# A two-layer graph-attention kernel: a small DRAM table, raw rows in the lanes, sorting in pairs and a paced gather queue

### What does this kernel compute?

```python
h = relu(layernorm(x))                                  # x: 4096 x 512
# layer 0: graph attention, 8 heads of 64, adj is 0/1 with about 8 ones in a row
hp = einsum('nd,hdf->hnf', h, W)
e = leaky_relu(f_src[:, :, None] + f_dst[:, None, :], 0.2)   # f_* = hp times the two halves of a
att = softmax(where(adj > 0, e, -9e15))
x = x + elu(att @ hp)
# layer 1: attention over given keys x2 and values v, same mask
h = relu(layernorm(x))
attn = softmax(where(adj > 0, q_of(h) @ keys.T / 8, -9e15))
x = x + attn @ v
```

### What was edited?

- The DRAM table holds 18 floats per node: 16 scores, the negated mean and the reciprocal deviation. The normalised rows are no longer stored.
- A gather for a lane therefore comes in two parts: 18 floats from the table, and the raw row of x (512 floats). VectorE or ScalarE then subtracts the mean and clips at zero ("rectify"); the reciprocal deviation goes into the attention weights. The node stage does the same: it clips x minus its mean, and the deviation enters in the scores and in the matmul that sums all rows.
- Tiles are sorted two at a time: 0 and 1 by the end of the node stage, 2 and 3 in pass 0.
- The lanes have two buffers. The chunks of x are no longer held back by a store, and more of them are loaded ahead; the adjacency tiles, the value sums, the masks and the gathers have new places and orders.
- Every gather now waits until the gather two before it has landed, whatever its kind. There are 116 gathers (40 of the table, 36 of lanes, 4 of own rows, 36 of keys and values) in place of 80.

```diff
+PAIR = 2
...
-HROW = D + 2 * H
+TROW = 2 * H + 2
...
 KR = 14
 XA_SLOT, WT_SLOT = 6, 4
-IN_XL = 32
-AHEAD = 3
...
+VB = 3
+NV = -(-NT // VB)
+AHEAD, SMALL_AHEAD = 2, 2
+CHUNKS_STORED = ((0, 4), (4, 7), (7, 8))
...
+def kv_before(n):
+
+    if n < KR:
+        return None
+    if n < KR + GS:
+        return n - KR
+    return None if n < 3 * GS else n - 2 * GS
+
...
-        xl = sb("xl", [P, GS, HROW])
-        xl_flat = xl[:].rearrange("p g c -> p (g c)")
+        xl = sb("xl", [P, GS, D])
+        xl_slots = xl[:].rearrange("p g d -> p (g d)")
+        lanes = [xl[:], slots[:, 0:GS * D].rearrange("p (g d) -> p g d", g=GS)]
+        va = slots[:, GS * D:(GS + VB) * D].rearrange("p (b d) -> p b d", b=VB)
...
+        def on_vector(s):
+
+            return () if s == 0 else (0, 2, 4, 6, 8)
+
+        def on_scalar(s):
+
+            return tuple(range(GS)) if s == 0 else (1, 3, 5, 7)
+
...
+                def sum_h(q):
+                    pe.wait_ge(x_rstd, q + 1)
+                    for j in range(CH):
+                        t = q * CH + j
                         for c in range(ND):
-                            last = pe.matmul(acc[c * 32:(c + 1) * 32, 0:P], share32[:], tile[:, c * P:(c + 1) * P],
-                                             start=first and t == 0, stop=last_one and t == CH - 1,
+                            last = pe.matmul(acc[c * 32:(c + 1) * 32, 0:P], sco[:, t, 2 * H + 1:TROW].to_broadcast((P, 32)),
+                                             xa[:, q % XA, j, c * P:(c + 1) * P], start=t == 0, stop=t == NT - 1,
                                              tile_position=(0, c * 32), skip_group_check=True)
-                    last.then_inc(signal, 1)
-
...
                 def load_x(q):
                     if q >= XA:
                         sp.wait_ge(x_used, q - XA + 1)
-                        sp.wait_ge(h_out[q - XA], 16)
                     sp.dma_start(xa[:, q % XA], x_t[:, q * CH:(q + 1) * CH, :]).then_inc(x_in[q % XA], 16)
 
...
+                def load_v(v):
+                    tiles = value_tiles(v)
+                    if v == 0:
+                        sp.wait_ge(done["wa"], 1)
+                    else:
+                        sp.wait_ge(va_used, v)
+                    sp.dma_start(va[:, 0:len(tiles), :], kv_t[:, tiles[0]:tiles[-1] + 1, 1, :]).then_inc(va_in, 16)
+
+                def store_table(first, end_chunk):
+                    sp.wait_ge(scores_kept, end_chunk)
+                    sp.dma_start(htab_t[:, first * CH:end_chunk * CH, :], sco[:, first * CH:end_chunk * CH, :]
                                  ).then_inc(score_out, 16)
 
...
+                def pace(small=False):
+
+                    if small and len(landed) >= SMALL_AHEAD:
+                        pool.wait_ge(*landed[-SMALL_AHEAD])
+                    elif len(landed) >= AHEAD:
+                        pool.wait_ge(*landed[-AHEAD])
+
...
+                def gather_lanes(s, g):
+                    if s >= 2:
+                        pool.wait_ge(agg_done, (s - 2) * GS + g + 1)
+                    pace()
+                    pool.indirect_dma_start(lanes[s % 2][:, g, :], None, x, bass.IndirectOffsetOnAxis(idx[:, s, g:g + 1], 0)
+                                            ).then_inc(lanes_in[s % 2][g], 16)
+                    landed.append((lanes_in[s % 2][g], 16 * (s // 2 + 1)))
+
+                def gather_table(s):
+                    for g in range(GS):
+                        pace(small=s > 0)
+                        pool.indirect_dma_start(sl[:, s, g, :], None, htab, bass.IndirectOffsetOnAxis(idx[:, s, g:g + 1], 0)
+                                                ).then_inc(table_in[g], 16)
+                        landed.append((table_in[g], 16 * (s + 1)))
+                    pace(small=s > 0)
+                    pool.indirect_dma_start(sl[:, s, GS, :], None, htab, bass.IndirectOffsetOnAxis(node_in[:, s:s + 1], 0)
+                                            ).then_inc(table_in[GS], 16)
+                    landed.append((table_in[GS], 16 * (s + 1)))
+
+                def gather_kv(n):
+                    before = kv_before(n)
+                    if before is not None:
+                        s, at = divmod(before, GS)
+                        pool.wait_ge(sums_done, s * NTRIO + at // TRIO + 1)
                     elif n >= KR:
-                        before, at = divmod(n - KR, GS)
-                        pool.wait_ge(sums_done, before * NTRIO + at // TRIO + 1)
-                    if n >= AHEAD:
-                        pool.wait_ge(*kv_landed(n - AHEAD))
-                    pool.indirect_dma_start(kv_rows(n), None, kv, bass.IndirectOffsetOnAxis(idx[:, s, g:g + 1], 0)
+                        pool.wait_ge(agg_done, (RT - 1) * GS)
+                    pace()
+                    pool.indirect_dma_start(kv_rows(n), None, kv,
+                                            bass.IndirectOffsetOnAxis(idx[:, n // GS, n % GS:n % GS + 1], 0)
                                             ).then_inc(kv_landed(n)[0], 16)
+                    landed.append(kv_landed(n))
 
                 def store(s):
                     pool.wait_ge(y_done, s + 1)
                     pool.indirect_dma_start(out, bass.IndirectOffsetOnAxis(row_in[:, s:s + 1], 0), xs[:, s, :], None
                                             ).then_inc(y_out, 16)
 
+                pool.wait_ge(rows_ready, 2)
                 gather_rows(0)
+                gather_rows(1)
                 pool.wait_ge(idx_done, 1)
-                for q in range(NCHUNK):
-                    pool.wait_ge(h_out[q], 16)
-                pool.wait_ge(score_out, 16 * NCHUNK)
-                gather_own(0)
+                pool.wait_ge(score_out, 16 * len(CHUNKS_STORED))
+                gather_table(0)
                 for g in range(GS):
-                    gather_h(0, g)
-                gather_rows(1)
+                    gather_lanes(0, g)
+                pool.wait_ge(mask_done, 2)
+                pool.wait_ge(done["wa"], 1)
+                gather_table(1)
+                for g in range(GS):
+                    gather_lanes(1, g)
+                pool.wait_ge(x_used, NCHUNK)
+                for n in (6, 7, 8):
+                    gather_kv(n)
+                pool.wait_ge(mask_done, RT)
+                pool.wait_ge(scanned, RT)
+                for n in range(6):
+                    gather_kv(n)
                 pool.wait_ge(idx_done, 2)
-                pool.wait_ge(x_used, NCHUNK)
-                pool.wait_ge(done["wa"], 1)
-                pool.wait_ge(mask_done, 2)
-                for p in range(RT - 1):
-                    s = p + 1
-                    if p:
-                        gather_rows(s)
-                        pool.wait_ge(idx_done, s + 1)
-                    gather_own(s)
-                    for g in range(GS):
-                        gather_h(s, g)
-                    for n in ((range(KR), (), range(KR, KR + GS))[p]):
-                        gather_kv(n // GS, n % GS)
-                for n in range(KR + GS, RT * GS):
-                    gather_kv(n // GS, n % GS)
+                gather_table(2)
+                for g in range(GS):
+                    gather_lanes(2, g)
+                gather_rows(2)
+                gather_rows(3)
+                gather_table(3)
+                for n in range(GS, KR):
+                    gather_kv(n)
+                for g in range(GS):
+                    gather_lanes(3, g)
+                for n in range(KR, RT * GS):
+                    gather_kv(n)
                 for s in range(RT):
                     store(s)
...
+                    own = slice(r * PAIR, (r + 1) * PAIR)
+                    link(dve.tensor_scalar(has[:], found[:, own, 0:S], 0.0, None, ALU.is_gt))
+                    dve.tensor_copy(keyi[:], found[:, own, 0:S])
+                    link(dve.reduce_sum(count[:, own], has[:], AX.X))
+                    dve.tensor_tensor(hot[:], const("degs")[:, None, :].to_broadcast((P, PAIR, NDEG)),
+                                      count[:, own, None].to_broadcast((P, PAIR, NDEG)), ALU.is_equal).then_inc(hot_done, 1)
...
-                    dve.wait_ge(x_rstd, q + 1)
-                    dve.scalar_tensor_tensor(nbx[:, part], mvx[:, part, 0], -1.0, rstdx[:, part], ALU.mult, ALU.mult
-                                             ).then_inc(x_nb, 1)
+                    dve.tensor_scalar(sco[:, part, 2 * H], mvx[:, part, 0], -1.0, None, ALU.mult).then_inc(x_mean, 1)
 
                 def keep_scores(q):
                     dve.wait_ge(strips, 2 * q + 2)
-                    tb.read(dve.tensor_copy(sco[:, q * CH:(q + 1) * CH, :],
-                                            tb.bank(("np", q))[:, 0:CH * 2 * H].rearrange("p (t c) -> p t c", t=CH)),
+                    part = slice(q * CH, (q + 1) * CH)
+                    dve.wait_ge(x_rstd, q + 1)
+                    tb.read(dve.tensor_tensor(sco[:, part, 0:2 * H],
```

(204 more changed lines are left out.)

606 lines of the change are left out of this document (309 added, 297 removed).

### Where does the old version spend its time?

The page is one execution under the profiler, slowest core; times in us unless marked ns, Lnnn a source line. Parts: engine busy times, 40 slices in busy tenths (PEclk is TensorE's granted clock), DMA queues, the critical chain, the costliest instruction groups (busy, mean ns, idle before and its releaser), DMA issues.

```text
span 379.1 us, 7104 instructions; the slowest of 8 cores (351.1 to 379.1 us)
## 1 busy us (share of the span) xinstructions
PE 223.2 (59%) x2345; PEld 175.7 (46%) x2345; DVE 152.8 (40%) x484; ACT 140.0 (37%) x266; POOL 82.0 (22%) x93
## 2 busy tenths in 40 slices
PE   0361773688801387700358749879679957886610
PEld 0361552466500276400247736767458845665410
DVE  0328535433076510038657257511455241265510
ACT  1071963288720223051054135521534344432110
POOL 2000010000055035542214300254220222302110
PEclk9999988769955568975555888978889998999665
DMA  7985599497348396879827811457984197911000
GB/s 176 305 296 222 137 302 244 143 282 274 118 96 220 86 329 170 246 210 288 277 70 201 273 35 30 138 165 176 313 276 140 7 327 236 322 58 57 30 28 5
DMA packets 25096, 69.28 MB, mean 183 GB/s; under 512 B 6368, under 2 KB 6368, under 8 KB 23520
## 3 DMA queue, kind: packets, MB, share of 16 engines
q1 hardware_dynamic: 16032, 36.99, 31.5%
q0 software_dynamic: 9024, 31.79, 28.2%
HBM read 59.07 MB, written 9.70 MB: 181 GB/s over the span
## 4 chain that ended last, share of the span: by engine, by line
PE 44%; DVE 24%; issue 13%; ACT 9%; DMA 3%; DVEq 1%; another core or an unknown queue 1%; ACTq 0%; SPq 0%; POOLq 0%
PE psum L480 11%; PE psum L338 8%; PE psum L493 5%; DVE nth L842 4%; PE psum L377 4%; DVE stx L932 4%; DMA acol_sb<-in_acol 3%; PE psum L522 3%; ACT aggT L1224 2%; PE psum L532 2%; PE psum L542 2%; PE psum L370 2%; PE psum L362 1%; ACT mask L1260 1%; PE psum L552 1%
## 5 line engine op out<-in xcount | busy, mean ns | idle before, releaser
L338 PE MATMUL psum<-cst,kvr 128*128 128x128 f32 x256 | 46.3, 317 | 20.4 <-ACT aggT L1224 14.5
L1224 ACT ACTIVATE aggT<-psum 128x512 f32<-128x512 f32 (+2 forms) x68 | 38.7, 574 | 37.7 <-PE psum L480 31.1
L480 PE MATMUL psum<-a,xl 128*128 128x112 f32 (+1 forms) x288 | 44.9, 325 | 7.2 <-ACT aggT L1224 3.7
L338 PEld LDWEIGHTS psum<-cst,kvr 128*128 128x128 f32 x256 | 33.3, 163 | 31.8 <-issue 31.3
L480 PEld LDWEIGHTS psum<-a,xl 128*128 128x128 f32 x288 | 42.9, 235 | 8.9 <-issue 8.6
L788 POOL DMA_INDIRECT kvr<-in_kv,idx x32 | 30.0, 939 | 67.7 <-DMA kvr<-in_kv,idx 36.9
L776 POOL DMA_INDIRECT xl<-htab,idx x36 | 34.0, 945 | 48.8 <-PE psum L480 41.3
L1224 ACT ACTIVATE kT<-psum 128x512 f32<-128x512 f32 x36 | 21.1, 596 | 24.1 <-PE psum L338 22.0
L1240 ACT ACTIVATE kvr<-kvr,nbx,rstdx 128x512 f32<-128x512 f32 x32 | 25.8, 814 | 2.2 <-DVE nbx L942 2.2
L522 PE MATMUL psum<-kT,q_blk 128*32 128x128 f32 x288 | 16.7, 306 | 9.7 <-ACT kT L1224 8.0
L493 PE MATMUL psum<-aggT,w_sb 128*64 128x128 f32 x256 | 18.0, 299 | 6.1 <-ACT aggT L1224 3.9
(11 more groups left out here) (169 smaller groups left out, 375.9 us busy)
## 6 DMA issues: line engine op xcount, KB each, us to landing
kvr<-in_x SPq DMA_DIRECT2D x8, 1024.0 KB, 10.1
htab<-kvr SPq DMA_DIRECT2D x8, 1024.0 KB, 7.2
adjb<-in_kv SPq DMA_DIRECT2D x8, 1024.0 KB
adjb<-in_adj SPq DMA_DIRECT2D x3, 2048.0 KB, 16.0
kvr<-in_adj SPq DMA_DIRECT2D x1, 2048.0 KB, 14.4
kvr<-in_wt SPq DMA_DIRECT2D x1, 1024.0 KB, 11.8
w_sb<-in_w SPq DMA_DIRECT2D x1, 1024.0 KB, 7.8
cst<-in_consts SPq DMA_DIRECT2D x1, 592.0 KB, 4.7
```

Source lines behind the costliest of these rows:

```text
L338: last = pe.transpose(bank[:, c * P:(c + 1) * P], of(c), ident)
L480: last = pe.matmul(agg[n % 2][:, c * P:c * P + w_], xl[:, g, c * P:(c + 1) * P], a0[:, g, :, 0:NB[g]], start=True, stop=True)
L1224: return act.activation(to, of, ACT.Copy)
```

### How long did it take before?

| What | Value |
|---|---|
| Time, median of 3 runs (lowest to highest) | 383.63 us (383.23 to 386.71) |
| Profiled execution, span of its slowest core | 379.1 us |
| Cores of the profiled execution | 351.1 to 379.1 us, mean TensorE clock 0.806 to 0.826 of full |
| TensorE matmul busy | 223.2 us (59%) |
| VectorE / ScalarE / GpSimd busy | 152.8 / 140.0 / 82.0 us |
| Moved by DMA | 69.28 MB, mean 183 GB/s |
| DRAM written | 9.70 MB |
| Chain that ended last | PE 44%, DVE 24%, issue 13%, ACT 9% |

### What happened to the run time?

Run time went up by 6.1%.

The changed kernel takes 407.48 us (median of 4 runs, 406.74 to 408.13) against 385.17 us for the kernel before (383.23 to 394.92). The ratio is 1.061, with a 95% interval of 1.054 to 1.067: slower by 6%. The ratio is of fast runs alone and leaves out the one of 394.92 us, 3% above the fastest of its kernel. The profiled execution spans 405.2 us on its slowest core, core 2. Both dies (cores 0 to 3 and 4 to 7) are slower than in the profile of the kernel before: their median cores take 401.3 and 398.8 us, before 375.7 and 356.0.

The account below looks back on a forecast made before the run. Bounds: the node stage, where loads share DMA engines with stores, and VectorE's sorting; then GpSimd's queue. From 88 us, 237 us of gathers reach about 325, plus 38 to the end gives 363, less 5: 358 us, range 336 to 380.

Parts of the forecast that it names:

- The node stage ends earlier, near 85 us: Node stage: without the eight 1 MB stores, it ends near 85 us instead of about 101 us.
- Tiles 2 and 3 are sorted off the chain, and the passes run some 40 us earlier: Pass 0 and later: the stretch opening with the scan at 171.06 us shrinks, passes could run some 40 us earlier.
- The first sums begin near 113 us: Between node stage and passes: with tiles 0 and 1 sorted inside the node stage, first sums move from 134.84 to 113 us.
- The gain doesn't reach the end, because GpSimd's queue takes over: GpSimd's gathers after the node stage: their queue sets the end, with the last gather issued at about 325 us.
- The term of 237 us for the queue: GpSimd's queue: keys and values 97 us, lanes and own rows 80 us, small gathers 60 us, 237 us in all.
- the tail from the last gather to the end: After the last gather: about 38 us to the end, where the old kernel needs 49, part of it TensorE's backlog.
- the 5 us taken off for quick landings: End of the sum: about 5 us less for quick landings, taking 363 us to 358 us.
- The strongest way to the other side: GpSimd's queue: each of 116 gathers takes 2.5 us, last out at 378 us, time 416 us; slower by over 1%: 0.10.

### Why was the prediction wrong?

The forecast was 358 us, with a range of 336 to 380; the time is 407.48 us. The main cause of the slowdown is GpSimd's queue of gathers. Each gather waits until the one two before it has landed, there are now 114 of them between the node stage and the last load of keys and values, and each takes 2.40 us, 271.2 us in all. The chain of waits runs over these gathers and their landings alone from 89 to 315.5 us. With 30 of the 40 small gathers left out (three tiles then used the entries of the first, so the output was not the reference's), the time was 361.2 us: 46.3 us less than the changed kernel and 6% less than the kernel before.

- *The node stage ends earlier, near 85 us.* Right within 2 us: TensorE's last work on the chunks ends at 87.0 us (before, 102.3). The last part of the table has landed at 89.2 us, and the first table gather is issued at 90.06 us; before, it was issued at 107.41.
- *Tiles 2 and 3 are sorted off the chain, and the passes run some 40 us earlier.* The first half is right: behind the node stage no sorting stands on the chain. The second is wrong: the first sums of the passes begin 7 us earlier, those of pass 3 33 us later (322.7 us, before 289.5).
- *The first sums begin near 113 us.* Wrong: 127.58 us. The first ten small gathers were forecast at 15 us and took 27.4, while plain loads moved 4.46 MB beside them. One of the ten, issued beside loads of 2.8 MB, landed after 10.13 us.
- *The gain doesn't reach the end, because GpSimd's queue takes over.* Right in kind, and this is where the forecast failed in size. The term of 237 us for the queue was 271.2 us: small gathers 79.5 us and not 60, lanes and own rows 92.5 and not 80 (although two of the four own rows go out before the queue begins), keys and values 99.2 and not 97. The start of the queue (90.1, not 88), the tail from the last gather to the end (43.9, not 38) and the 5 us taken off for quick landings, which didn't come, make up the rest: 2.1 + 34.2 + 5.9 + 5 = 47.2 us, from 358 to the 405.2 of the profile.
- *What was mis-sized in the term.* First, the small gathers: 1.5 us each is what they cost where no plain load ran beside them, 15.6 and 15.7 us for two of the sets of ten. The other two sets took 27.4 and 20.8 us, beside plain loads of 4.46 and 1.57 MB, which is 18.2 us of the 34.2. The forecast took nothing for transfers of other queues beside its gathers. (The third set also began behind slow landings of keys and values, and no run moved the plain loads away, so their share of the 18.2 us is not shown.) Second, the lanes: nine took 21.0 to 22.5 us, not 18. A gather paced at two should cost half of its landing and of the 0.75 us from a landing to the issue that waited for it, with landings of 3.6 to 4.2 us an estimated 2.2 to 2.5 us, where the forecast had 2.0. For an undisturbed small gather the same rule gives (2.4 + 0.75) / 2 = 1.6 us and for keys and values (4.4 to 4.6 us) 2.6 to 2.7, which the forecast had nearly right; with single slower landings they took 2.8 on average. The Trainium skill, on the page "DMA: Bandwidth & Descriptors", section "Anatomy of one DMA — SWDGE (gpsimd) path", gives about 2.0 us plus bytes/436e3 us for one transfer issued by GpSimd, which would make an estimated 2.0, 2.6 and 3.2 us for the small rows (9 KB), the lanes (256 KB) and the keys and values (512 KB); the trace has 2.4, 3.6 to 4.2, and 4.4 to 4.6 us, the same order and each longer.
- *The strongest way to the other side: small gathers cost as much as large ones, every gather takes 2.5 us, time 416 us.* In number that is nearly what happened: 2.40 us on average and 407.5 us. Its mechanism holds in part: small gathers took 2.0 us on average and as much as large ones only beside plain loads (2.7 in the first set), lanes 2.4, keys and values 2.8. It should have had more than one chance in ten. The forecast's own sum had the old tail of 49 us down to 38; with the tail kept it gave 88 + 237 + 49 = 374 us, 10 us from the old time, and an error of a twentieth in the 237 us is already more than that.

How the 22 us come together, from runs of different sessions: the pace of two alone, put on the kernel before, costs 14.3 us (397.0 against 382.7). All the rest of the change adds 10.5 us to that (407.5 against 397.0). The sum is 24.8 and not 22.3 us, because the kernel before took 382.7 us in one session and 385.2 in the other. Of this rest 30 small gathers cost 46.3 us with the pace of two, and what remains, the stores of 8 MB gone and the sorting off the chain among it, gives back 397.0 - 361.2 = 35.8 us. How those 35.8 us divide wasn't tried.

Is the pace then the mistake? Not by the metric. With three gathers in flight the changed kernel took 415.0 us and with eight 438.3 us, because one die got slower as the other got faster. Only the small gathers let eight deep gave something, 15.2 us (392.3 us), and with eight in flight and a fill of GpSimd's between gathers it was 10.0 us (397.5 us). Neither reaches the kernel before. Fewer gathers gave most, 46.3 us; no run shows a kernel that has them fewer and still computes the reference's output.

### What carries over to other kernels?

Where one engine issues all gathers and paces itself by their landings, count them and multiply by (landing + time to the next issue) / depth before anything else, with the landing as it is beside the loads that run at that time. Bytes matter little there: at a pace of two, undisturbed, a gather of 72 bytes a row took 1.56 us of the queue, and one of 2 KB a row about 2.4. Here 30 of the gathers that came from splitting one in two cost 46.3 us, more than the 35.8 us that all the rest of the change, the pace apart, gave back, the saved stores of 8 MB among it. Look at each die of the chip before a queue is made deeper: the slowest core may be on the one that gets worse.

### What did the runs show of the hardware?

- The two dies answered to the depth of GpSimd's queue in opposite ways. With two, three and eight gathers in flight, die 1 took 399, 351 and 320 us, die 0 401, 403 and 429 us, by the medians of their cores in the profiled runs. The kernel before had 375.7 us on die 0 and 356.0 on die 1; with every gather of it paced at two, 388.4 and 389.2 us.
- On a core of die 0, with eight in flight, a plain load that SyncE issues and whose buffer was free at 108.1 us was issued at 150.1 us, 9 us after the end of a row of 41 close gathers (90 to 141 us); TensorE waited 46.4 us for it. On a core of die 1 such loads went out within the same row of gathers. With eight allowed in flight but a gap of 1.2 us between a gather's end and the next one's start, both dies took 393 to 394 us. Whether the gaps help or the smaller number in flight that goes with them, and why it is one die only, stays open.
- A small gather issued beside fresh plain loads of 2.8 MB took 10.13 us to land, against a median of 2.4 us. Sets of ten small gathers took 15.6 and 15.7 us of the queue with no plain load beside them, 20.8 us beside 1.57 MB and 27.4 us beside 4.46 MB.
- From the landing of a gather to the issue of the one that waited for it 0.75 us passed; without a wait, one gather followed another by 1.21 us with eight in flight.
